# A mixer, scan, attention and experts block: one table for Exp and Ln on ScalarE, and bias add with row minimum in one VectorE operation for each head

## The chip, the cores and the metric

The kernel runs on one core of a Trainium2 chip. The metric is the device time of one execution in microseconds. The core has five engines that each work through a queue of their own in order: TensorE (PE; its weight loads are listed as PEld), VectorE (DVE), ScalarE (ACT), GpSimd (POOL), and SyncE (SP), which starts the transfers here. They are tied together by semaphores: an instruction that waits holds back all that stands behind it in its queue.

## The reference, cut to what matters

The input is `x`, 32 sequences of 128 tokens with 128 features. Four layers follow each other: a mixture of 8 experts (`mix`), a selective scan over 256 channels with 16 states (`pre` and `scan`), attention with 16 heads and one extra "null" key (`att`), and a second mixture of 15 experts (`ffn`). The parts that the change touches are these:

```
delta = softplus(dt @ dt_proj_w + dt_proj_b)            # pre: Exp, then Ln
h     = exp(delta * A) * h + delta * B * u              # scan, 16 states
u     = silu(conv(...));  res = silu(...)               # pre
sim   = q @ [null_k, k].T * scale + [null_bias, attn_bias]
sim   = where(causal, neg, sim); sim = where(mask, sim, neg)
attn  = softmax(sim)                                    # over 129 keys
out   = layernorm((attn @ [null_v, v]) @ Wo)
```

## The kernel before, in words

The 32 sequences are worked in 8 groups of 4 (`g` = 0 to 7), 512 tokens at a time. The five stages of a group are split into small items (`pre.sp/3` is item `sp` of stage `pre` of group 3), and a table of 1347 items, `ORDER`, says in which sequence they are issued. Every engine walks the same table and issues its own part of each item, so the table sets the order of each queue. Neighbouring groups overlap: while group `g` is in its scan, group `g - 1` is in attention, `g - 2` in its experts and `g + 1` in the first mixture.

- `pre.d` and `pre.sp` make `delta`. PE writes two halves into PSUM banks, VectorE adds a bias and clamps (L1092, twice), ScalarE takes Exp (L791) and Ln (L793) of the first half and then of the second, and VectorE combines each half with PSUM again (L1097, twice). The PSUM banks come free with these.
- `scan.a`, `scan.h` and `scan.r` do a state each: decay = Exp on ScalarE (L814), the recurrence on VectorE (L1116, two halves), the readout on VectorE (L1122). GpSimd makes the drive before (L657) and sums after (L667).
- `att.S0` to `att.S3` are the scores of the four sequences of a group. PE writes four banks of four heads each (L1399); VectorE adds `bias` into `sc` (L1158, 128x512 for each bank), and takes the row maximum with negated sign over 129 columns (L1130, 128x516 for each bank). The 129th column holds the null score, which ScalarE copies there (L859). `att.P` on ScalarE is Exp with the row maximum as bias and the row sum as second output (L865, 16 heads).
- ScalarE holds one set of function tables at a time. Where the next function is not in it, an ACT_TABLE_LOAD stands before the instruction. `preload_act_table_set` asks for a set by name: once at the start (L679) and once after each `pre.r1` (L776). Silu (L767, L774) is not in the set of Exp and Ln.
- Four PSUM banks (`work`) are handed round in the table's order; PE waits for a bank until its last user has read it. For a score bank that is VectorE's bias add (`released`).
- `set.last` prepares what attention and the experts need: GpSimd puts NEG above the diagonal of `bias` (L642), VectorE forms the null key and three bf16 parts of two rows, ScalarE copies PSUM.

Of the kernel before, what the change touches and what calls it, by code (L numbers as in the profile page):

```python
# [59 lines left out]
class WorkBanks:  # L60
# [11 lines left out]
    set.mix mix.xT/0 mix.lgA/0 mix.router/0 mix.cwA/0 mix.m0/0 mix.m1/0 mix.m2/0 mix.m3/0 mix.m4/0 mix.xT/1 mix.moe/0  # L72
    mix.xy/0 set.scan mix.norm/0 mix.lgA/1 mix.xnT/0 mix.router/1 pre.u0/0 pre.u1/0 pre.su0/0 pre.su1/0 set.last
    pre.bc/0 mix.cwA/1 scan.rows/0 pre.d/0 pre.sp/0 pre.du/0 scan.b0/0 scan.b1/0 mix.m0/1 mix.m1/1 scan.c0/0 scan.b2/0
    scan.a0/0 scan.h0/0 scan.skip/0 scan.r0/0 pre.r0/0 mix.m2/1 scan.c1/0 scan.b3/0 scan.a1/0 scan.h1/0 scan.r1/0
    scan.b4/0 mix.m3/1 scan.a2/0 mix.m4/1 scan.h2/0 scan.a3/0 scan.c2/0 scan.r2/0 scan.h3/0 mix.moe/1 mix.xy/1
    mix.norm/1 scan.b5/0 scan.c3/0 scan.r3/0 pre.r1/0 scan.a4/0 scan.c4/0 scan.h4/0 scan.b6/0 scan.r4/0 scan.b7/0
    scan.a5/0 scan.h5/0 mix.xnT/1 scan.c5/0 scan.a6/0 scan.r5/0 scan.c6/0 scan.h6/0 mix.xT/2 scan.r6/0 scan.b8/0
    scan.a7/0 scan.b9/0 scan.c7/0 scan.h7/0 scan.r7/0 scan.a8/0 scan.h8/0 pre.u0/1 scan.a9/0 scan.b10/0 scan.c8/0
    scan.r8/0 scan.h9/0 mix.lgA/2 scan.a10/0 scan.c9/0 mix.router/2 pre.su0/1 pre.u1/1 mix.cwA/2 scan.r9/0 scan.b11/0  # L80
    pre.su1/1 scan.b12/0 scan.h10/0 pre.r0/1 scan.c10/0 scan.r10/0 mix.m0/2 scan.a11/0 scan.b13/0 scan.h11/0
    scan.a12/0 scan.c11/0 scan.h12/0 pre.bc/1 scan.a13/0 scan.r11/0 pre.d/1 scan.c12/0 scan.b14/0 scan.r12/0
    scan.h13/0 scan.c13/0 scan.b15/0 scan.r13/0 scan.a14/0 scan.c14/0 scan.h14/0 scan.r14/0 scan.a15/0 scan.c15/0
    scan.h15/0 scan.r15/0 pre.sp/1 mix.m1/2 scan.c0/1 scan.a0/1 att.end/0 pre.du/1 mix.m2/2 scan.rows/1 att.op/0
    scan.skip/1 scan.b0/1 scan.b1/1 att.norm/0 scan.h0/1 pre.r1/1 scan.r0/1 scan.b2/1 mix.m3/2 att.xn2T/0 scan.a1/1
    att.q0/0 scan.b3/1 scan.c1/1 scan.h1/1 scan.r1/1 att.mask/0 att.q1/0 att.q2/0 att.q3/0 scan.a2/1 att.q4/0
# [5 lines left out]
    scan.b10/1 scan.a8/1 att.P3/0 scan.h8/1 scan.a9/1 scan.r8/1 scan.h9/1 pre.u0/2 scan.c9/1 scan.a10/1 scan.b11/1
    scan.r9/1 pre.u1/2 pre.su0/2 scan.b12/1 scan.h10/1 pre.su1/2 scan.c10/1 scan.a11/1 scan.r10/1 mix.cwA/3 scan.h11/1
    scan.a12/1 scan.h12/1 att.V1/0 scan.c11/1 scan.b13/1 att.N3/0 pre.bc/2 scan.a13/1 scan.r11/1 pre.d/2 scan.c12/1
    scan.h13/1 pre.sp/2 scan.b14/1 scan.rows/2 att.W1/0 scan.r12/1 mix.m0/3 scan.a14/1 mix.m1/3 scan.b15/1 scan.c13/1
    att.T2/0 scan.r13/1 scan.h14/1 att.V2/0 scan.a15/1 scan.c14/1 scan.r14/1 scan.h15/1 pre.r0/2 att.W2/0 scan.c15/1
    scan.r15/1 pre.r1/2 pre.du/2 mix.m2/3 mix.m3/3 att.end/1 att.mask/1 att.T3/0 scan.b0/2 scan.a0/2 scan.h0/2
    att.V3/0 scan.skip/2 att.op/1 scan.b1/2 att.norm/1 att.W3/0 scan.c0/2 scan.a1/2 att.xn2T/1 ffn.norm/0 scan.b2/2
    scan.r0/2 scan.h1/2 att.q0/1 att.q1/1 scan.b3/2 att.q2/1 ffn.xfT/0 att.q3/1 scan.a2/2 scan.c1/2 ffn.lgD/0 att.q4/1
    scan.h2/2 ffn.z15/0 ffn.router/0 scan.r1/2 scan.a3/2 att.q5/1 att.q6/1 att.q7/1 mix.m4/3 scan.h3/2 mix.xT/4  # L100
    att.k/1 att.v/1 att.S0/1 scan.c2/2 ffn.cwD/0 scan.r2/2 scan.a4/2 scan.b4/2 att.S1/1 ffn.acc-1/0 ffn.e0/0 scan.c3/2
    scan.b5/2 scan.r3/2 att.P0/1 scan.h4/2 mix.moe/3 scan.a5/2 scan.c4/2 ffn.e1/0 mix.xy/3 att.N0/1 scan.r4/2 ffn.e2/0
    ffn.e3/0 scan.h5/2 att.P1/1 ffn.e4/0 ffn.e5/0 scan.c5/2 mix.norm/3 att.T0/1 scan.a6/2 att.V0/1 scan.b6/2 att.N1/1
    scan.r5/2 scan.b7/2 scan.h6/2 att.S2/1 scan.c6/2 scan.a7/2 mix.xnT/3 scan.b8/2 att.T1/1 scan.r6/2 att.S3/1
    ffn.e6/0 att.P2/1 att.W0/1 scan.h7/2 scan.b9/2 scan.c7/2 ffn.e7/0 ffn.e8/0 scan.r7/2 ffn.e9/0 scan.b10/2 scan.c8/2
    scan.a8/2 att.P3/1 scan.h8/2 ffn.e10/0 scan.r8/2 mix.lgA/4 ffn.e11/0 mix.router/4 scan.a9/2 pre.u0/3 ffn.e12/0
    att.N2/1 scan.c9/2 pre.su0/3 scan.h9/2 scan.b11/2 att.V1/1 scan.r9/2 mix.cwA/4 scan.a10/2 ffn.e13/0 scan.h10/2
    scan.b12/2 scan.c10/2 pre.u1/3 scan.r10/2 scan.a11/2 scan.h11/2 pre.su1/3 mix.m0/4 scan.c11/2 scan.r11/2 pre.bc/3
# [168 lines left out]
def mixture_block_kernel(nc, A, out):  # L277
# [6 lines left out]
    with ExitStack() as ctx:  # L284
# [1219 lines left out]
```

## Time and profile before

| | us |
|---|---|
| median of 3 runs | 1177.56 |
| lowest, highest | 1175.41, 1177.67 |
| the profiled execution | 1176.46 |
| its span, first to last instruction | 1174.3 |
| busy in the span: PE, DVE, ACT, POOL | 968.9, 924.6, 767.4, 736.6 |

The profiled execution is 2.2 us longer than its span. A row of instructions gives line, engine, operation, tiles and shapes, count, then busy time with the mean length of one in ns, then the idle time of the engine in front of them and what ended it. Lengths of neighbours overlap a little on VectorE and ScalarE, so what an instruction costs its queue is read from start to start.

### The profile page before, as it was taken

The numbers are of one execution on the slowest core, as the hardware profiler recorded it, in microseconds if no ns is written. First come the engines' busy times: TensorE is split into PE (matmuls) and PEld (weight loads), VectorE is DVE, ScalarE is ACT, GpSimd is POOL, SyncE is SP. The second block draws the span as 40 slices with busy tenths as digits, with TensorE's granted clock in tenths as the row PEclk, the third lists the DMA queues.
The fourth block names the chain that finished last, engine by engine and source line by source line (L and its number), as shares of the span: only waits on it lengthen the run. The fifth ranks groups of instructions, "written<-read, shape, count | busy, mean of one in ns | idle before, by whom it ended". The sixth has DMA issues, their size and how long they took to land. (4 is left out here: it accounts for less than half of the span.)

```text
span 1174.3 us, 17078 instructions
## 1 busy us (share of the span) xinstructions
PE 968.9 (83%) x5420; PEld 612.9 (52%) x5420; DVE 924.6 (79%) x1689; ACT 767.4 (65%) x1993; POOL 736.6 (63%) x318
## 2 busy tenths in 40 slices
PE   4874768668899879988998889979988888779988
PEld 2522225424566546654575457545664656546756
DVE  2548878788899799987898799978997788966424
ACT  1365467778677767776776877776777677546720
POOL 1138876788396766786486757975678758951300
PEclk9866758788999899998999999989999999989989
DMA  6221111011123113311122112311232112302113
GB/s 159 62 64 50 40 54 40 28 45 33 45 82 109 47 47 99 102 46 51 53 81 82 58 45 83 100 64 48 61 94 83 44 60 71 101 12 83 55 32 122
DMA packets 64127, 77.29 MB, mean 66 GB/s; under 512 B 13574, under 2 KB 31918, under 8 KB 64038
## 3 DMA queue, kind: packets, MB, share of 16 engines
q1 hardware_dynamic: 64038, 76.20, 21.5%
q8 instruction: 44, 0.72, 0.3%
q14 instruction: 45, 0.37, 0.1%
HBM read 73.58 MB, written 2.61 MB: 65 GB/s over the span
## 5 line engine op out<-in xcount | busy, mean ns | idle before, releaser
L667 POOL TENSOR_TENSOR y_sum<-y_sum,chain 128x1024 f32<-128x1024 f32 x128 | 303.4, 2370 | 197.3 <-DVE chain L1122 187.3
L657 POOL TENSOR_TENSOR chain<-du,b_wide 128x1024 f32<-128x1024 f32 x128 | 306.4, 2402 | 42.7 <-DVE du L1104 34.7
L1116 DVE TENSOR_TENSOR_SCAN chain<-decay,chain 128x512 f32<-128x512 f32 x256 | 297.6, 1205 | 20.1 <-ACT decay L814 10.3
L865 ACT ACTIVATE sc<-sc,neg_max 128x129 f32<-128x129 f32 x512 | 197.8, 389 | 15.2 <-DVE neg_max L1130 15.2
L814 ACT ACTIVATE decay<-delta,a_neg 128x508 f32<-128x508 f32 x256 | 169.1, 684 | 57.9 <-DVE chain L1116 57.5
L673 POOL TENSOR_TENSOR sc<-sc,den 128x2048 f32<-128x2048 f32 x32 | 116.3, 3638 | 94.3 <-DVE den L1167 94.3
L1433 PEld LDWEIGHTS ffn_sum<-f_w,fh 128*128 128x128 f32 x960 | 128.3, 198 | 83.4 <-DVE fh L1189 42.1
L1122 DVE TENSOR_TENSOR chain<-chain,c_wide 128x1024 f32<-128x1024 f32 x128 | 154.9, 1210 | 13.3 <-PE c_wide L1354 12.0
L1433 PE MATMUL ffn_sum<-f_w,fh 128*128 128x128 f32 x960 | 134.3, 285 | 14.8 <-DVE fh L1189 14.6
L1189 DVE SCALAR_TENSOR_TENSOR fh<-work,f_nb,cw_wide 128x512 f32<-128x512 f32 x120 | 88.0, 742 | 57.6 <-PE work L1273 44.8
L1273 PE MATMUL work<-xf_t,f_w 128*128 128x512 f32 x240 | 130.8, 629 | 0.5 <-DVE sc L1158 0.5
L1354 PE MATMUL c_wide<-bc,sel_bc 96*128 96x512 bf16 x128 | 54.5, 426 | 61.1 <-DVE chain L1122 61.0
L865 ACT ACTIVATION_READ_ACCUMULATOR sc<-sc,neg_max 128x1 f32 x512 | 96.2, 188 | 0.0
L1158 DVE TENSOR_TENSOR sc<-work,bias 128x512 f32<-128x512 f32 x128 | 84.7, 683 | 12.5 <-PE work L1399 12.3
L874 ACT ACTIVATE p_t<-work 128x512 f32<-128x512 f32 x128 | 67.8, 598 | 29.5 <-PE work L1410 29.4
L1130 DVE TENSOR_REDUCE neg_max<-sc 128x4 f32<-128x516 f32 x128 | 84.5, 681 | 0.0
L1427 PE MATMUL work<-w_o,o_t 128*128 128x128 f32 x512 | 71.8, 300 | 9.9 <-ACT o_t L882 5.9
L1410 PE MATMUL work<-ident,sc 128*128 128x128 f32 x512 | 68.7, 284 | 13.1 <-DVE sc L1158 4.6
L1427 PEld LDWEIGHTS work<-w_o,o_t 128*128 128x128 f32 x512 | 69.1, 214 | 19.5 <-ACT o_t L882 5.9
L1419 PE MATMUL work<-p_t,v_a 128*64 128x512 f32 x256 | 67.9, 648 | 6.4 <-DVE delta L1097 5.1
L1410 PEld LDWEIGHTS work<-ident,sc 128*128 128x128 f32 x512 | 59.2, 146 | 22.9 <-DVE sc L1158 7.2
L1273 PE MATMUL work<-x2n_t,w_q 128*128 128x512 f32 x128 | 64.6, 630 | 7.8 <-ACT x2n_t L825 6.7
(218 smaller groups left out, 1528.0 us busy)
## 6 DMA issues: line engine op xcount, KB each, us to landing
b_wide<-b_dram SPq DMA_DIRECT2D x128, 256.0 KB, 3.2
cw_wide<-cw_dram SPq DMA_DIRECT2D x120, 256.0 KB, 3.6
x_n<-in_x_dram SPq DMA_DIRECT2D x8, 256.0 KB, 3.9
out_dram<-x_n SPq DMA_DIRECT2D x8, 256.0 KB, 2.2
f_w<-in_L_ffn_eW_dram SPq DMA_DIRECT2D x2, 960.0 KB
bias<-in_fside_16xSxS_dram SPq DMA_DIRECT2D x4, 256.0 KB
w_q<-in_L_cond_Wq_dram SPq DMA_DIRECT2D x1, 512.0 KB
w_o<-in_L_cond_Wo_dram SPq DMA_DIRECT2D x1, 512.0 KB
```

The costliest lines, as they stand in the source:

```text
L657: pool.tensor_tensor(slot.rearrange("p (h t) -> p h t", h=2), du[:], b_wide[:, k % 4, :].unsqueeze(1).to_broadcast([P, 2, T]), ALU.mult).t ...
L667: pool.tensor_tensor(y_sum[:], y_sum[:], chain_slot(s, g), ALU.add).then_inc(*pool_scan.done(f"y{s}", g))
L673: pool.tensor_tensor(p, p, den[:, b % 2, :].unsqueeze(2).to_broadcast([P, NH, P]), ALU.mult).then_inc(*pool_att.done(f"pn_{b}", g))
L814: act.activation(decay[h][:].rearrange("p (b l) -> p b l", b=GB)[:, :, 1:], delta[:, g % 2, h, :].rearrange("p (b l) -> p b l", b=GB)[:, : ...
L865: ins = act.activation(sc[:, s, h, :], sc[:, s, h, :], ACT.Exp, bias=neg_max[:, s, h:h + 1], accum_out=den[:, s, h:h + 1])
L1116: dve.tensor_tensor_scan(half, decay[h][:], half, 0.0, ALU.mult, ALU.add).then_inc(*dve_scan.done(f"state{s}_{h}", g))
L1122: dve.tensor_tensor(halves, halves, c_wide[:].unsqueeze(1).to_broadcast([P, 2, T]), ALU.mult).then_inc(*dve_scan.done(f"read{s}", g))
L1189: dve.scalar_tensor_tensor(out=fh[:, e % 3, :], in0=out_of(f"z{e}")[:], scalar=f_nb1[:, e:e + 1], in1=cw_wide[:, e % 3, :], op0=ALU.max, o ...
L1273: return pe.matmul(o[:], lhsT, rhs, start=True, stop=True)
L1410: ins = pe.transpose(seq(o, j), sc[:, b % 2, 4 * i + j, 0:P], ident[:])
L1427: ins = pe.matmul(o[:, 0:P], o_t[:, k, :], w_o[:, k, :], start=(k == 0), stop=(k == 7))
L1433: ins = pe.matmul(seq(ffn_sum, b), seq(hidden, b), weights, start=False, stop=stop, skip_group_check=True)
```

## The change

- `ORDER` is another table of the same 1347 items.
- ScalarE's program keeps note of whether Silu ran since the last load, and asks for the set with Exp and Ln before every Exp or Ln that follows one; the preload at the start and after `pre.r1` are gone.
- All scores are kept with turned sign: `k`, the null weights, `bias` and the mask are negated, and Exp uses scale -1. `set.last` gets a ScalarE copy of `bias` (128x2048) with scale -1, for which GpSimd's select now waits.
- In place of L1158 and L1130, `tensor_tensor_reduce` adds the bias, keeps the result in `sc`, and takes the row minimum together with the null score in one call for each head. The semaphore still comes once for each bank of four heads, now behind its fourth. `att.P` waits for the fourth bank and for the null copy.

```diff
-    set.mix mix.xT/0 mix.lgA/0 mix.router/0 mix.cwA/0 mix.m0/0 mix.m1/0 mix.m2/0 mix.m3/0 mix.m4/0 mix.xT/1 mix.moe/0
+    set.mix mix.xT/0 mix.lgA/0 mix.router/0 mix.cwA/0 mix.m0/0 mix.m1/0 mix.m2/0 mix.m3/0 mix.m4/0 mix.moe/0 set.scan
...
-            act.preload_act_table_set("natural_log_exp_and_others")
+            table = {"silu": None}
+
+            def exp_and_ln():
+
+                if table["silu"] is not False:
+                    act.preload_act_table_set("natural_log_exp_and_others")
+                table["silu"] = False
...
+                if part == "last":
+                    act.activation(bias[:], bias[:], copy, scale=-1.0).then_inc(*act_set.done("bias"))
...
-                    if h == 1:
-                        act.preload_act_table_set("natural_log_exp_and_others")
...
                 elif item == "sp":
+                    exp_and_ln()
...
-                    pool.wait_ge(*all_loaded("last"))
-                    pool.affine_select(out=bias[:], in_=bias[:], compare_op=ALU.is_ge, fill=NEG, base=0,
+                    pool.wait_ge(*act_set.at("bias"))
+                    pool.affine_select(out=bias[:], in_=bias[:], compare_op=ALU.is_ge, fill=-NEG, base=0,
...
-                    act.activation(k_t[:], out_of("k")[:], copy).then_inc(*act_att.done("k", g))
+                    act.activation(k_t[:], out_of("k")[:], copy, scale=-1.0).then_inc(*act_att.done("k", g))
...
-                    act.wait_ge(*dve_att.at(f"mx3_{b}", g))
+                    exp_and_ln()
+                    act.wait_ge(*act_att.at(f"nc_{b}", g))
+                    act.wait_ge(*dve_att.at(f"s3_{b}", g))
                     for h in range(NH):
                         ins = act.activation(sc[:, s, h, :], sc[:, s, h, :], ACT.Exp, bias=neg_max[:, s, h:h + 1],
-                                             accum_out=den[:, s, h:h + 1])
+                                             scale=-1.0, accum_out=den[:, s, h:h + 1])
...
-            def maxima(b, s, i, g):
-
-                dve.wait_ge(*dve_att.at(f"s{i}_{b}", g))
-                if i == 0:
-                    dve.wait_ge(*act_att.at(f"nc_{b}", g))
-                dve.tensor_reduce(neg_max[:, s, 4 * i:4 * i + 4], sc[:, s, 4 * i:4 * i + 4, :], AX.X, ALU.max,
-                                  negate=True).then_inc(*dve_att.done(f"mx{i}_{b}", g))
...
-                        dve.tensor_tensor(sc[:, s, 4 * i:4 * i + 4, 0:P],
-                                          out_of(f"s{i}_{b}")[:].rearrange("p (h j) -> p h j", h=4),
-                                          bias[:, 4 * i:4 * i + 4, :], ALU.add).then_inc(*dve_att.done(f"s{i}_{b}", g))
-                        if i:
-                            maxima(b, s, i - 1, g)
-                    maxima(b, s, 3, g)
+                        if i == 0:
+                            dve.wait_ge(*act_att.at("null", g))
+                        for h in range(4 * i, 4 * i + 4):
+                            ins = dve.tensor_tensor_reduce(out=sc[:, s, h, 0:P], in0=out_of(f"s{i}_{b}")[:, (h % 4) * P:(h % 4 + 1) * P],
+                                                           in1=bias[:, h, :], scale=1.0, scalar=s_null[:, b, h:h + 1],
+                                                           op0=ALU.add, op1=ALU.min, accum_out=neg_max[:, s, h:h + 1])
+                        ins.then_inc(*dve_att.done(f"s{i}_{b}", g))
```

VectorE's queue at the first score block of the program (`att.S0/0`) stood so before; `chain` is a scan state, `sc` the scores, `neg_max` the row maxima.

```order
L1122 TENSOR_TENSOR chain<-chain,c_wide 128x1024
L1158 TENSOR_TENSOR sc<-work,bias 128x4x128 x2
L1130 TENSOR_REDUCE neg_max<-sc 128x4
L1158 TENSOR_TENSOR sc<-work,bias 128x4x128
L1130 TENSOR_REDUCE neg_max<-sc 128x4
L1158 TENSOR_TENSOR sc<-work,bias 128x4x128
L1130 TENSOR_REDUCE neg_max<-sc 128x4 x2
```

It stands so now; the first two and the last of the sixteen heads are shown.

```order
L1140 TENSOR_TENSOR chain<-chain,c_wide 128x1024
L1171 ISA sc,neg_max<-work,bias,s_null 128x128
L1171 ISA neg_max 128x1
L1171 ISA sc,neg_max<-work,bias,s_null 128x128
L1171 ISA neg_max 128x1
...
L1171 ISA sc,neg_max<-work,bias,s_null 128x128
L1171 ISA neg_max 128x1
L1134 SCALAR_TENSOR_TENSOR chain<-decay,chain 128x512 x2
```

Eight instructions of 512 columns became 32: a head is one instruction of 128 columns and a second one of one column that stores the minimum. Nothing else of VectorE stands between the heads of a block.

ScalarE's queue at `pre.sp` of group 4 stood so before; `delta` is the softplus, `a_n` and `p_t` are copies of other stages.

```order
L874 ACTIVATE p_t<-work 128x512 x4
L814 ACTIVATE decay<-delta,a_neg 128x4x127 x2
L791 ACTIVATE delta<-delta 128x512
L793 ACT_TABLE_LOAD
L793 ACTIVATE delta<-delta 128x512
L791 ACT_TABLE_LOAD
L791 ACTIVATE delta<-delta 128x512
L793 ACT_TABLE_LOAD
L793 ACTIVATE delta<-delta 128x512
L889 ACTIVATE a_n<-work 128x128
```

It stands so now, for the same group.

```order
L828 ACTIVATE decay<-delta,a_neg 128x4x127 x2
L891 ACTIVATE p_t<-work 128x512 x4
L804 ACTIVATE delta<-delta 128x512
L806 ACTIVATE delta<-delta 128x512
L804 ACTIVATE delta<-delta 128x512
L806 ACTIVATE delta<-delta 128x512
L906 ACTIVATE a_n<-work 128x128
```

Three loads are gone. Over the program ScalarE's queue has 75 table loads before and 42 now.

At the start, ScalarE's queue from the first load for Silu to the softplus of group 0 stood so before (`u_c` is the Silu of the convolution).

```order
L767 ACT_TABLE_LOAD
L767 ACTIVATE u_c<-work,cols 128x512 x2
L706 ACTIVATE out_t<-work 128x256
L710 ACTIVATE sc<-work 128x15
L781 ACTIVATE bc<-work 96x512
```

It stands so now.

```order
L713 ACTIVATE bias<-bias 128x2048
L716 ACTIVATE out_t<-work 128x256
L720 ACTIVATE sc<-work 128x15
L780 ACT_TABLE_LOAD
L780 ACTIVATE u_c<-work,cols 128x512 x2
L793 ACTIVATE bc<-work 96x512
```

The copies of `set.last` moved ahead of the load and of both Silus.

## Rows read from the trace of the kernel before

**Rows 1.** The page: busy time of each engine (share of the span), instructions

```profile
PE 968.9 (83%) x5420; PEld 612.9 (52%) x5420; DVE 924.6 (79%) x1689; ACT 767.4 (65%) x1993; POOL 736.6 (63%) x318
```

**Rows 2.** Stretches: us; PE, PEld, DVE, ACT, POOL busy; clock, DMA, GB/s

```profile
300.00:1043.50 743.50, 646.51 (x3826) 420.02 (x3825) 651.12 (x1129) 531.76 (x1429) 540.48 (x218) 0.96 0.22 68
1043.50:1174.30 130.80, 117.07 (x749) 82.30 (x748) 57.82 (x153) 54.80 (x192) 14.36 (x4) 0.96 0.21 68
```

**Rows 3.** VectorE's waits, 100 to 1043 us: total us, times, longest

```profile
DVE delta L1097 <- ACT delta L793: 22.2, 11, 3.1
```

**Rows 4.** PE's wait of the same stretch for VectorE's readouts

```profile
PE c_wide L1354 <- DVE chain L1122: 59.1, 28, 7.3
```

**Rows 5.** Groups by line and form, ScalarE's table loads: those before Ln

```profile
L793 ACT ACT_TABLE_LOAD x16 | 20.5, 1283 | 0.3
```

**Rows 6.** Timeline, VectorE around a softplus: start, us, operation [idle before]

```profile
391.33 1.34 DVE L1092 TENSOR_SCALAR delta<-work,cols 128x512 f32<-128x512 f32 x2
...
396.46 0.75 DVE L1097 SCALAR_TENSOR_TENSOR delta<-work,cols,delta 128x512 f32<-128x512 f32 x1 [0.48 <-ACT delta L793]
400.35 0.75 DVE L1097 SCALAR_TENSOR_TENSOR delta<-work,cols,delta 128x512 f32<-128x512 f32 x1 [3.13 <-ACT delta L793]
```

**Rows 7.** Timeline, ScalarE, the softplus of the last group

```profile
902.30 0.63 ACT L791 ACTIVATE delta<-delta 128x512 f32<-128x512 f32 x1 [1.38 <-DVE delta L1092]
902.95 1.28 ACT L793 ACT_TABLE_LOAD   x1
904.24 0.63 ACT L793 ACTIVATE delta<-delta 128x512 f32<-128x512 f32 x1
...
908.13 0.63 ACT L793 ACTIVATE delta<-delta 128x512 f32<-128x512 f32 x1
```

**Rows 8.** Timeline, VectorE, one score block and the two operations behind it

```profile
1070.06 1.29 DVE L1158 TENSOR_TENSOR sc<-work,bias 128x512 f32<-128x512 f32 x2 [0.25 <-PE work L1399]
1071.26 0.68 DVE L1130 TENSOR_REDUCE neg_max<-sc 128x4 f32<-128x516 f32 x1
...
1073.65 1.28 DVE L1130 TENSOR_REDUCE neg_max<-sc 128x4 f32<-128x516 f32 x2
1074.84 1.40 DVE L1189 SCALAR_TENSOR_TENSOR fh<-work,f_nb,cw_wide 128x512 f32<-128x512 f32 x2
```

**Rows 9.** Groups by line and form, VectorE: count, busy us, mean ns

```profile
L1122 DVE TENSOR_TENSOR chain<-chain,c_wide 128x1024 f32<-128x1024 f32 x128 | 154.9, 1210 | 13.3 <-PE c_wide L1354 12.0
...
L1158 DVE TENSOR_TENSOR sc<-work,bias 128x512 f32<-128x512 f32 x128 | 84.7, 683 | 12.5 <-PE work L1399 12.3
...
L1000 DVE TENSOR_SCALAR y_n<-y_n,mv_mix,rstd_mix 128x128 f32<-128x128 f32 x32 | 10.4, 386 | 11.6 <-ACT rstd_mix L719 5.8 <-POOL x_n L647 5.8
...
L993 DVE BATCH_NORM_AGGREGATE mv_att<-stats_att 128x2 f32<-128x6 f32 x32 | 3.0, 156 | 0.3
```

**Rows 10.** Timeline, VectorE, short operations in pairs

```profile
1061.79 0.08 DVE L1023 MATCH_VALUE_LOAD rest_ffn<-top_ffn,pr_ffn 128x8 f32 x1
1061.86 0.17 DVE L1023 MATCH_REPLACE8 rest_ffn<-top_ffn,pr_ffn 128x24 f32<-128x24 f32 x1
1061.94 0.08 DVE L1023 MATCH_VALUE_LOAD rest_ffn<-top_ffn,pr_ffn 128x8 f32 x1
```

**Rows 11.** Timeline, ScalarE, from the first Silus to the first softplus

```profile
55.83 0.69 ACT L767 ACTIVATE u_c<-work,cols 128x512 f32<-128x512 f32 x1 [2.75 <-PE work L1325]
...
59.81 0.18 ACT L710 ACTIVATE sc<-work 128x15 f32<-128x15 f32 x1 [3.02 <-PE work L1250]
...
67.81 1.28 ACT L791 ACT_TABLE_LOAD   x1
...
74.92 0.63 ACT L793 ACTIVATE delta<-delta 128x512 f32<-128x512 f32 x1
```

**Rows 12.** Timeline, PE, the product that follows the Silus

```profile
60.81 3.74 PE L1336 MATMUL work<-u_c,xp_t 128*104 128x512 f32 x4 [0.37 <-DVE eb_s L982]
```

**Rows 13.** Timeline, VectorE, the last operation of its set-up

```profile
60.48 0.28 DVE L982 TENSOR_TENSOR eb_s<-work,sc 15x128 f32<-15x128 f32 x1 [4.57 <-PE work L1255]
```

More of the change, by code:

```diff
@@ L82 @@
[L82 to L86, printed above, removed]
@@ L92 @@
[L92 to L96, printed above, removed]
@@ L192 @@
-    ffn.e11/7 ffn.e12/7 ffn.e13/7 ffn.e14/7 ffn.acc14/7 ffn.fin/7
+    set.mix mix.xT/0 mix.lgA/0 mix.router/0 mix.cwA/0 mix.m0/0 mix.m1/0 mix.m2/0 mix.m3/0 mix.m4/0 mix.moe/0 set.scan
+    mix.xy/0 mix.norm/0 mix.xT/1 mix.xnT/0 mix.lgA/1 mix.router/1 pre.u0/0 pre.u1/0 set.last pre.su0/0 pre.su1/0
+    pre.bc/0 pre.d/0 pre.sp/0 scan.rows/0 pre.du/0 mix.cwA/1 mix.m0/1 mix.m1/1 scan.skip/0 scan.b0/0 scan.a0/0
+    scan.c0/0 scan.b1/0 scan.h0/0 scan.b2/0 scan.a1/0 scan.r0/0 scan.h1/0 scan.b3/0 scan.a2/0 pre.r0/0 scan.c1/0
@@ new lines @@
+    mix.cwA/2 pre.su1/1 scan.r9/0 scan.h10/0 scan.c10/0 scan.r10/0 mix.m0/2 scan.b12/0 scan.a11/0 scan.h11/0 mix.m1/2
+    scan.b13/0 scan.c11/0 scan.r11/0 scan.a12/0 pre.bc/1 scan.b14/0 scan.h12/0 scan.c12/0 scan.r12/0 scan.b15/0
+    pre.r1/1 scan.a13/0 pre.d/1 scan.c13/0 scan.h13/0 scan.a14/0 scan.rows/1 scan.r13/0 scan.c14/0 scan.h14/0
+    scan.a15/0 scan.r14/0 scan.h15/0 scan.c15/0 scan.r15/0 pre.sp/1 mix.m2/2 att.end/0 scan.a0/1 pre.du/1 att.mask/0
+    scan.b0/1 mix.m3/2 att.op/0 att.norm/0 scan.h0/1 scan.b1/1 scan.skip/1 scan.c0/1 scan.r0/1 mix.m4/2 att.xn2T/0
@@ new lines @@
+    att.N3/0 pre.r0/2 scan.h14/1 pre.r1/2 mix.m3/3 mix.m4/3 scan.c14/1 scan.a15/1 scan.r14/1 att.T2/0 scan.rows/2
+    scan.c15/1 att.mask/1 att.V2/0 scan.h15/1 scan.r15/1 att.end/1 att.T3/0 scan.a0/2 pre.du/2 scan.skip/2 att.W2/0
+    att.op/1 att.V3/0 att.norm/1 att.W3/0 att.xn2T/1 scan.b0/2 ffn.norm/0 att.q0/1 scan.c0/2 scan.h0/2 ffn.xfT/0
+    scan.b1/2 mix.xT/4 ffn.lgD/0 ffn.router/0 att.q1/1 att.q2/1 scan.a1/2 att.q3/1 att.q4/1 att.q5/1 scan.r0/2
+    att.q6/1 ffn.cwD/0 scan.h1/2 scan.b2/2 scan.a2/2 scan.b3/2 scan.c1/2 mix.lgA/4 scan.r1/2 att.q7/1 scan.b4/2
@@ new lines @@
+    scan.r14/3 att.T2/2 ffn.acc14/1 scan.c15/3 scan.h15/3 pre.d/4 scan.r15/3 pre.sp/4 scan.rows/4 pre.du/4 att.W1/2
+    att.end/3 scan.b0/4 scan.a0/4 att.N3/2 att.V2/2 mix.m1/5 att.mask/3 ffn.fin/1 scan.h0/4 mix.m2/5 att.W2/2
+    scan.b1/4 scan.skip/4 att.op/3 att.T3/2 scan.c0/4 att.norm/3 scan.a1/4 att.V3/2 scan.r0/4 att.xn2T/3 att.W3/2
+    scan.h1/4 scan.c1/4 ffn.norm/2 att.q0/3 scan.b2/4 att.q1/3 scan.r1/4 scan.b3/4 mix.m3/5 scan.a2/4 scan.b4/4
+    mix.m4/5 ffn.xfT/2 att.q2/3 scan.h2/4 ffn.lgD/2 scan.a3/4 scan.c2/4 scan.h3/4 att.q3/3 att.q4/3 att.q5/3
@@ new lines @@
+    scan.a14/4 scan.h14/4 mix.m1/6 scan.c14/4 scan.a15/4 scan.rows/5 scan.r14/4 scan.h15/4 ffn.acc14/2 att.V2/3
+    att.T3/3 scan.c15/4 scan.r15/4 mix.m2/6 ffn.fin/2 att.end/4 pre.r1/5 pre.du/5 att.W2/3 scan.b0/5 mix.m3/6 att.op/4
+    scan.a0/5 att.V3/3 scan.b1/5 scan.h0/5 scan.c0/5 scan.a1/5 att.W3/3 att.norm/4 scan.skip/5 scan.b2/5 att.xn2T/4
+    ffn.norm/3 mix.m4/6 scan.r0/5 att.q0/4 scan.h1/5 ffn.xfT/3 scan.b3/5 att.q1/4 scan.a2/5 scan.h2/5 att.q2/4
+    scan.a3/5 ffn.lgD/3 scan.c1/5 ffn.router/3 att.q3/4 mix.xT/7 att.q4/4 scan.r1/5 att.mask/4 att.q5/4 att.q6/4
@@ L251 @@
     "att": {"end": ["yg"], "op": ["x2"], "norm": NORM_V,
-            **{f"S{b}": [f"s0_{b}"] + [f"{w}_{b}" for i in (1, 2, 3) for w in (f"s{i}", f"mx{i - 1}")] + [f"mx3_{b}"]
+            **{f"S{b}": [f"s{i}_{b}" for i in range(4)]
                for b in range(GB)},
```

228 lines of the change are left out of this document (112 added, 116 removed).

## The prediction

> **What bounds the kernel now.** I began with the busy times of the page. PE leads with 83% of the span and VectorE has 79% [rows 1], but both are means over a start, a body and an end, so the windows came next. From 300 to 1043.5 us PE and VectorE are both busy for 87% (646.5 and 651.1 of 743.5 us) at a granted clock of 0.96, so neither can be filled much further [rows 2]. From 1043.5 on only the last group's attention and two rounds of experts are left: PE works 117 of 130.8 us and VectorE 58 [rows 2]. So the end is PE's, and the body is read from the waits.
>
> There PE's largest wait is for VectorE's readout of the scan state before (59.1 us) [rows 4], which says that in the body PE is kept waiting by VectorE more than the other way. VectorE's own largest wait is the one for ScalarE's softplus: 22.2 us in 11 waits, up to 3.1 us each [rows 3]. I therefore take VectorE's queue as the bound of the body: work added to it lengthens the body, a wait taken out of it shortens it, as long as PE can follow.
>
> **The tables.** A load takes 1283 ns on ScalarE [rows 5]. The queue has 75 before and 42 now: 33 fewer, 42 us of ScalarE's 767. Most of that is free time on an engine that is busy for 65% [rows 1], so I count a load only where VectorE waits behind it. That place is the softplus: after VectorE's clamps of 1.34 us together it waits 0.48 us for the first half and 3.13 us for the second [rows 6]. ScalarE shows why: Exp at 902.30, load, Ln at 904.24, load, Exp, load, Ln at 908.13, so a half costs 2 x 0.63 us of work and up to two loads of 1.28 us between [rows 7]. Without the three loads the first half is out 1.3 us after its clamp and the second 1.3 us later. In the new order VectorE has one readout (1.2 us [rows 9]) between the clamps and the first combine in five of the seven groups of the body, and more in the other two. Clamp one ends at 0.7, clamp two at 1.3, the readout at 2.5; the first half is out at 2.0 and the second at 3.3, while VectorE would ask for it at 3.1. About 0.4 us of wait with the semaphore, times seven groups, is 2.8 of the 22.2 us: a gain of 19.4 us. I keep 17.5, since some of VectorE's time there will be met by the next wait, that for PE's products. This is the largest term.
>
> On the price of a load the Trainium skill ("ScalarE: Activation LUTs", What ACT_TABLE_LOAD costs) says more: 1283 ns and about 1380 ns of draining, some 2.66 us for each switch. Here the load begins at 902.95 and the next function at 904.24 [rows 7], so the second half of that price is not in this trace; by the page three loads would cost 8 us, more than the whole stretch shows between the two ends.
>
> **The scores.** A block of 16 heads takes VectorE from 1070.06 to 1074.84, 4.78 us, or 0.299 us a head [rows 8]. The trace has no `tensor_tensor_reduce`, so I build its price. The slope between 1024 and 512 columns is (1210 - 683) / 512 = 1.03 ns a column [rows 9]. Eight operations of about 512 columns in 4.78 us are 0.598 us each from start to start [rows 8], so the part that does not depend on columns is 0.598 - 0.53 = 0.065 us, and 128 columns cost 0.197 us. The new operation also reads a column as a starting value. The two operations with such a column that follow the block take 1.40 us together against 1.29 for two without [rows 8], about 0.06 us each. Storing the minimum is an instruction of one column. The nearest rows are the short pairs in which the second instruction uses what the first left in the engine: load and replace start every 0.15 us, 0.075 each with 8 and 24 columns [rows 10], so 0.06 for one. That is 0.197 + 0.06 + 0.06 = 0.32 us a head and 5.13 us a block, 0.35 more than before. 28 blocks lie in the body: +10 us.
>
> The ends of this price: if the column and the store both hide behind the stream, a head costs 0.197 us and the body wins 28 x 1.63 = 46 us; if nothing overlaps, as in the slowest operation of 128 columns (0.386) and the longest of the very short ones (0.156) [rows 9], a head costs 0.54 us and the body loses 28 x 3.9 = 109 us. I take 0.32, since the pairs are the nearest rows.
>
> Here a rule of the Trainium skill speaks against the change: "Vector Engine (DVE) Microarchitecture Reference", 5.2, gives about 75 ns for each instruction on top of its columns, for programs of several micro-operations too. By that a head would be an estimated 0.133 + 0.075 + 0.06 + 0.075 = 0.343 us, 5.5 us a block, +20 us in place of +10; the total would be near 1180 instead of 1170. The row above shows 0.065 for streams of 512 columns and 0.075 for the pairs of short ones, so the trace supports both; this result is one of the rivals.
>
> **Banks, start and end.** A score bank comes free with its bias add: at 0.7, 1.3, 2.5 and 3.7 us after the block's start before, and at 1.3, 2.6, 3.8 and 5.1 now. PE's next user of each bank, and the readout product that stands behind it in PE's queue, can be 0.6 to 1.4 us later. In the body I count +3 us for 28 blocks, a tenth of a microsecond each, since PE is rarely at the bank already: VectorE is the later of the two. At the end the blocks lie nearer to PE's path: two to three blocks of 0.35 us, +1 us.
>
> At the start ScalarE's two Silus of group 0 now stand behind the last copy of the set-up, which ends at 59.99 [rows 11]; with the load (1.28) and both Silus (0.69 each, a little overlapped) they end at 62.6, and PE's product starts then and not at 60.81 [rows 12]: +1.8. The softplus gives back more. Its first load ran at 67.81 with the clamped values due at 68.5, and its last Ln ended at 75.55 [rows 11]. Now one load stands in front, hidden behind the clamp, and four functions of 0.63 us end near 71.1: -4.4. Net -2.6. The negated copy of `bias` has four times the columns of a function of 0.63 us [rows 7], so under 2.5 us; GpSimd's select and VectorE's set-up behind it come that much later. VectorE then waits 4.57 us for PE's last transposition of the set-up anyway [rows 13], so I cost it at nothing; without this cover it is +2.5. The signs in other copies and in Exp's scale change no shape: nothing.
>
> **The order.** Every queue is reordered. No row of before prices that; with 92 us of VectorE's time idle in the body it can win or lose some 10 us. I take nothing and put it into the range.
>
> **The sum.** Against the profiled execution: 1176.5 - 17.5 + 10 + 3 + 1 - 2.6 = 1170.4. The median of the runs is 1.1 us above that execution. I say 1170.
>
> **The rivals.**
> - *Heads nearer to 0.34 us* (the rule above; by rows, if the store shows its whole 0.08 us [rows 10]): 1170 + 10 = 1180. For it: the pairs' 0.075. Against: 0.065 for the streams.
> - *Dear heads, slower than before.* One mechanism: the store can't enter until the stream has left the engine, so each head pays 0.283 us (0.683 less 384 columns) plus the column and 0.08 to 0.156 us, some 0.45 us. A block is then 7.2 us, +2.4, times 28 is +68 instead of +10: 1228. All other terms of the sum are -16, so the kernel is slower than before from 16 / 448 = 0.036 us above 0.299, a head of 0.335 us. Against: the pairs of rows 10 do overlap.
> - *The wait changes its place.* With the softplus in time, PE at 87% is next, and PE holds its place for score banks that come 0.6 to 1.4 us later. If a third of the 1.4 us shows in 28 blocks (+13 in place of +3) and a third of the softplus gain is met by PE's products, 1170 + 10 + 6 = 1186. For it: PE's busy share. Against: PE's 59 us of waiting for readouts, which shrink with VectorE's.
> - *Cheap heads.* The column or the store hides: 0.26 us a head, 4.15 us a block, -18 instead of +10: 1142.
>
> **Chances.** Forecast 0.42 (its own range 1161 to 1178), heads of 0.34 us 0.16, dear heads 0.09, the wait elsewhere 0.18, cheap heads 0.15. A change under 0.2%, 2.4 us, can't be told from none here. Faster takes nine tenths of the forecast, all cheap heads and a little of the rest: 0.55. No change takes parts of the forecast, of the 0.34 us heads and of the moved wait: 0.13. Slower is what remains: 0.32. The range of eight in ten reaches down to 1146, which leaves out the lower half of the cheap heads, and up to 1200, which leaves out most of the dear ones.
>
> **What would show it.** Right: 42 loads; VectorE's waits for ScalarE's softplus under 5 us in all; blocks of 5.1 us with starts 0.32 us apart from head to head; the body (start of scan to the last product of scan and gate) shorter by about 4 us and the end no longer than 132. Wrong: heads over 0.335 us; a VectorE that loses the softplus waits but shows them again before PE's products or the decays; or PE's waits for the scores growing past 20 us.

## The result and the profile after

The changed kernel takes 1112.76 us (median of 4 runs, 1110.42 to 1113.86) against 1177.12 for the one before: a ratio of 0.945 [0.944, 0.947], 64 us less (in brackets, here and below, the 95% interval of the ratio to the kernel before). I had said 1170, at least 1146. The sign was right, the size was not, and 1112.76 lies below the range.

The page of the kernel after, busy time of each engine, answers to [rows 1]. The busy times fall little (VectorE by 21 us, ScalarE by 43), the span by 63: most of the time came out of waits.

```profile
PE 942.8 (85%) x5420; PEld 598.7 (54%) x5420; DVE 903.9 (81%) x2457; ACT 723.9 (65%) x1961; POOL 732.6 (66%) x318
```

I cut the span where VectorE starts `du` of group 0 (the scan begins) and where it starts the last product of scan and gate. That gives a start, a body and an end: 76.4, 967.1 and 130.8 us before, 79.2, 904.4 and 127.6 after. So 62.7 of 63.1 us lie in the body. One stretch each, the body of before and then of after (us; PE, PEld, DVE, ACT, POOL busy; clock, DMA, GB/s):

```profile
76.40:1043.50 967.10, 801.46 (x4486) 503.56 (x4486) 836.45 (x1419) 687.49 (x1757) 715.98 (x291) 0.92 0.21 63
```

```profile
79.20:983.60 904.40, 780.50 (x4514) 491.43 (x4512) 817.65 (x2093) 646.72 (x1731) 711.91 (x291) 0.95 0.23 68
```

VectorE's idle time in the body went from 967.1 - 836.5 = 130.7 to 86.8 us (-43.9), its work from 836.5 to 817.7 (-18.8). The middle and the end as [rows 2] had them: both engines are now busy for 91% of the middle.

```profile
300.00:983.60 683.60, 620.94 (x3788) 405.22 (x3786) 624.42 (x1668) 496.25 (x1394) 535.78 (x217) 0.98 0.25 75
983.60:1111.20 127.60, 110.79 (x724) 78.92 (x724) 55.98 (x249) 52.99 (x187) 14.41 (x4) 0.98 0.22 67
```

VectorE's wait for the softplus [rows 3] is gone but for 0.7 us: the combine's group by line has 1.0 us of idle time before it. PE's wait for VectorE's readouts [rows 4], shown at its product `c_wide`, which the next readout uses, fell from 59.1 to 41.6 us (second fence, 100 to 983 us).

```profile
L1115 DVE SCALAR_TENSOR_TENSOR delta<-work,cols,delta 128x512 f32<-128x512 f32 x16 | 11.6, 742 | 1.0 <-ACT delta L806 0.7
```

```profile
PE c_wide L1365 <- DVE chain L1140: 41.6, 21, 6.7
```

ScalarE's table loads by line, for [rows 5]: 42, none before Ln, and of the same length. Then the softplus of the last group, for [rows 7]: four functions in a row, 2.5 us in place of 6.5.

```profile
L684 ACT ACT_TABLE_LOAD x21 | 26.9, 1283 | 0.4
L788 ACT ACT_TABLE_LOAD x11 | 14.1, 1283 | 0.2
L780 ACT ACT_TABLE_LOAD x9 | 11.5, 1283 | 0.2
L706 ACT ACT_TABLE_LOAD x1 | 1.3, 1283 | 4.2 <-POOL ones L637 4.2
```

```profile
868.28 0.63 ACT L804 ACTIVATE delta<-delta 128x512 f32<-128x512 f32 x1 [2.83 <-DVE delta L1110]
868.94 0.63 ACT L806 ACTIVATE delta<-delta 128x512 f32<-128x512 f32 x1
869.48 0.61 ACT L804 ACTIVATE delta<-delta 128x512 f32<-128x512 f32 x1
870.12 0.63 ACT L806 ACTIVATE delta<-delta 128x512 f32<-128x512 f32 x1
```

Heads of a score block on VectorE, for [rows 8]: a readout starts 0.27 us after its main operation, and the next main operation starts in the same moment. So the readout adds nothing that the rows show; no run leaves it out. A head takes 0.272 us from start to start, a block 4.35 us against 4.78.

```profile
1004.67 0.35 DVE L1171 CUSTOM_DVE_ANT_0 sc<-work,bias,s_null 128x128 f32<-128x128 f32 x1
1004.94 0.08 DVE L1171 DVE_READ_ACCUMULATOR2_ANT neg_max<- 128x1 f32 x1
1004.94 0.35 DVE L1171 CUSTOM_DVE_ANT_0 sc<-work,bias,s_null 128x128 f32<-128x128 f32 x1
1005.21 0.08 DVE L1171 DVE_READ_ACCUMULATOR2_ANT neg_max<- 128x1 f32 x1
```

At the start ScalarE's negated copy of the bias runs at 52.63 (1.89 us) and delays nothing: with the new order and tables but without this copy the scan begins at 79.5, with it at 79.2. But PE waits 6.56 us for the input of group 1 (timeline of PE): its load is issued by the item `mix.xT/1`, which the new table has behind `set.scan` and so behind the set-up's loads in SP's queue. SP issues it at 37.2 us; before, it had issued it at 6.5, and PE made the same product at 33.5 us.

```profile
48.07 1.09 PE L1275 MATMUL work<-ident,x_n 128*128 128x128 f32 x4 [6.56 <-DMA x_n<-in_x_dram]
```

### The profile page after: what moved, and what is told of

It is laid out like the page before. It is cut to its first block and busy times, and to the rows that moved or that the text cites. A ratio compares the mean times of both kernels' runs of the same rounds, so it can differ in the third digit from the quotient of the medians.

```text
span 1111.2 us, 17815 instructions
## 1 busy us (share of the span) xinstructions
PE 942.8 (85%) x5420; PEld 598.7 (54%) x5420; DVE 903.9 (81%) x2457; ACT 723.9 (65%) x1961; POOL 732.6 (66%) x318
## 5 line engine op out<-in xcount | busy, mean ns | idle before, releaser
L657 POOL TENSOR_TENSOR chain<-du,b_wide 128x1024 f32<-128x1024 f32 x128 | 305.5, 2398 | 43.6 <-DVE du L1122 37.2
L1134 DVE TENSOR_TENSOR_SCAN chain<-decay,chain 128x512 f32<-128x512 f32 x256 | 297.4, 1203 | 14.3 <-POOL chain L657 12.0
L1444 PEld LDWEIGHTS ffn_sum<-f_w,fh 128*128 128x128 f32 x960 | 125.9, 195 | 73.1 <-issue 41.6
L1171 DVE CUSTOM_DVE_ANT_0 sc<-work,bias,s_null 128x128 f32<-128x128 f32 x512 | 141.2, 346 | 15.2 <-PE work L1410 15.0
L1444 PE MATMUL ffn_sum<-f_w,fh 128*128 128x128 f32 x960 | 131.6, 281 | 9.1 <-DVE fh L1200 8.8
L1284 PE MATMUL work<-xf_t,f_w 128*128 128x512 f32 x240 | 127.1, 614 | 6.5 <-DVE neg_max L1171 4.4
L1365 PE MATMUL c_wide<-bc,sel_bc 96*128 96x512 bf16 x128 | 52.0, 406 | 46.4 <-DVE chain L1140 45.4
L891 ACT ACTIVATE p_t<-work 128x512 f32<-128x512 f32 x128 | 66.9, 597 | 15.4 <-PE work L1421 15.3
L1410 PEld LDWEIGHTS work<-k_t,q_t 64*128 64x128 f32 x1024 | 71.8, 197 | 1.8
L1438 PE MATMUL work<-w_o,o_t 128*128 128x128 f32 x512 | 64.8, 280 | 8.1 <-ACT o_t L899 6.4
L1410 PE MATMUL work<-k_t,q_t 64*128 64x128 f32 x1024 | 71.6, 281 | 0.0
L1438 PEld LDWEIGHTS work<-w_o,o_t 128*128 128x128 f32 x512 | 61.3, 195 | 18.8 <-ACT o_t L899 7.7
L1430 PE MATMUL work<-p_t,v_a 128*64 128x512 f32 x256 | 64.8, 618 | 4.4 <-ACT p_t L891 1.5
```

The source lines that it names most:

```text
L657: pool.tensor_tensor(slot.rearrange("p (h t) -> p h t", h=2), du[:], b_wide[:, k % 4, :].unsqueeze(1).to_broadcast([P, 2, T]), ALU.mult).t ...
L1134: dve.tensor_tensor_scan(half, decay[h][:], half, 0.0, ALU.mult, ALU.add).then_inc(*dve_scan.done(f"state{s}_{h}", g))
L1171: ins = dve.tensor_tensor_reduce(out=sc[:, s, h, 0:P], in0=out_of(f"s{i}_{b}")[:, (h % 4) * P:(h % 4 + 1) * P], in1=bias[:, h, :], scale=1 ...
L1284: return pe.matmul(o[:], lhsT, rhs, start=True, stop=True)
L1410: last.append(pe.matmul(o[:, j * P:(j + 1) * P], q_t[r:r + 64, head_at(4 * quad + j) // 2, tok], k_t[r:r + 64, tok], start=False, stop=(j ...
L1438: ins = pe.matmul(o[:, 0:P], o_t[:, k, :], w_o[:, k, :], start=(k == 0), stop=(k == 7))
```

## The experiments

**All eight combinations.** Six kernels between before and after take one or two of the three parts: the order, the scores and ScalarE's function tables. "Old tables" is the kernel after with `exp_and_ln()` emptied and the two old preloads put back; "old scores" is the kernel before with `exp_and_ln()` put in. The edit of the order is the text of `ORDER` alone.

> The kernel before with nothing changed but the table ORDER, which is that of the kernel after. Theory A, the three parts each carry a share and add up (heads of 0.272 us in place of 0.299 give 28 x 0.43 = 12 us, the softplus waits about 20, and what is left of the 64 us, some 30, is the order): about 1148 us, 1140 to 1156. Rival B, nearly all of it is the order: 1115 to 1130. Rival C, nearly all of it is the code on ScalarE and VectorE: 1170 to 1177. Rival D, the order only fits the new code, and the old code in it runs into waits: 1178 or more.

> The kernel after with the ORDER of the kernel before: both code parts (tables and scores), old order. Theory A: 1177 - 12 - 20 = 1145 us, 1138 to 1152. Rival B (the order does it): 1165 or more. Rival C (the code does it): 1112 to 1122. Rival D agrees with A here.

> The kernel before with only the new table scheme (old order, old score operations, no turned signs). Theory A: 1157 us (1152 to 1162), VectorE's waits for the softplus under 5 us in place of 22. Rival B: 1172 to 1177, since the wait saved there comes back at PE's products. Rival C, the tables are the whole: under 1130.

> The kernel before with only the new scores (turned signs, one call for each head, copy of the bias); old order, old table scheme. Theory A: 1165 us (1161 to 1169): 32 blocks 0.43 us shorter, 28 of them in the body, the rest of VectorE unchanged. Rival B: 1173 to 1177, the saved time shows as waits for PE's scores. Rival C, the scores are the whole, since the banks and the exponentials that follow come earlier: under 1130.

> The kernel before with the new ORDER and the new table scheme, old score operations. After the first four runs theory E: the tables are worth about 38 us in either order, and the new order suffers with the old scores because VectorE's row maximum waits 19 us for ScalarE's copy of the null score. By E: 1188.6 - 38 = 1150 us (1144 to 1156), and the wait for the null copy still 15 to 20 us. Rival F: the order suffered from table loads in front of that copy, so with the new tables the wait goes too: 1130 to 1138.

> The kernel after with the old table scheme: new ORDER, new scores. By E the wait of 19 us is gone and VectorE's work is 13 us less than in the order alone, so 1188.6 - 19 - 13, and 6 back for the copy of the bias at the start: about 1160 us (1150 to 1166). Rival F: the scores gain nothing in this order either, 1185 or more (they cost 6 us in the old one).

| order, scores | old tables | new tables |
|---|---|---|
| old, old | 1175.7 | 1137.8, 0.969 [0.966, 0.972] |
| old, new | 1181.7, 1.005 [1.003, 1.006] | 1147.2, 0.975 [0.973, 0.978] |
| new, old | 1188.6, 1.011 [1.008, 1.013] | 1149.6, 0.978 [0.975, 0.980] |
| new, new | 1158.0, 0.985 [0.982, 0.988] | 1112.8, 0.945 [0.944, 0.947] |

The tables are worth 34 to 45 us wherever they stand. The order and the scores each make the kernel slower alone (by 13 and 6 us) and gain only together: with the new tables the order costs 12 us under the old scores and gains 34 under the new. Theory A (parts that add up) fell, and so did B and C: the tables alone came out at 1137.8, below A's range and above C's, and the scores alone at 1181.7, above the ranges of all three. D held, and E's 1150 and 1160 were met (1149.6 and 1158.0).

*Tables alone.* The body is 31.0 us shorter, all of it VectorE's idle time: 130.7 to 99.5, of which 22.2 are the softplus and 9 are other waits that shrank with it, for instance the one for `c_wide` from 12.0 to 8.7. The start is 5.7 us shorter:

```profile
70.70:1006.80 936.10, 788.05 (x4486) 499.42 (x4486) 836.62 (x1419) 644.20 (x1724) 716.14 (x291) 0.93 0.21 65
```

*Scores alone.* In the body VectorE works 13.6 us less and idles 9.3 us more, so only 4.3 remain. Its waits show where the time went: those for PE's products at `fh` (the experts' hidden layer) and at `sc` grew from 8.8 to 14.3 and from 5.5 to 10.3 us. And the copy of the bias costs 5.4 us at the start: in the old order it comes late, and VectorE's set-up waits for the select behind it.

The body of this kernel, then the two waits in the body of before:

```profile
81.80:1044.60 962.80, 795.64 (x4486) 496.39 (x4486) 822.81 (x2093) 686.41 (x1757) 715.91 (x291) 0.93 0.20 63
```

```profile
DVE fh L1189 <- PE work L1273: 8.8, 19, 1.3
DVE sc L1158 <- PE work L1399: 5.5, 11, 2.1
```

And with the new scores:

```profile
DVE fh L1200 <- PE work L1284: 14.3, 22, 1.4
...
DVE q_t L975 <- POOL bias L642: 11.6, 1, 11.6
DVE sc L1171 <- PE work L1410: 10.3, 13, 2.2
```

*Order alone.* VectorE's waits in the body have a row that the kernel before doesn't have at all: the row maximum waits for the null score that ScalarE copies into the 129th column, eight times.

```profile
DVE delta L1097 <- ACT delta L793: 20.1, 10, 3.1
DVE neg_max L1130 <- ACT sc L859: 19.3, 8, 3.7
```

The timeline shows one: VectorE asks at 457.8, and ScalarE reaches the copy at 459.54, behind 16 exponentials of the block before.

```profile
459.87 0.69 DVE L1130 TENSOR_REDUCE neg_max<-sc 128x4 f32<-128x516 f32 x1 [2.11 <-ACT sc L859]
```

```profile
459.16 0.39 ACT L865 ACTIVATE sc<-sc,neg_max 128x129 f32<-128x129 f32 x1
459.45 0.19 ACT L865 ACTIVATION_READ_ACCUMULATOR sc<-sc,neg_max 128x1 f32 x1
459.54 0.22 ACT L859 ACTIVATE sc<-s_null 128x16 f32<-128x16 f32 x1
```

The two tables say why. The old one has `att.S1` ahead of `att.P0` and `att.S3` ahead of `att.P2` in every group. The new one turns five of the first pairs (groups 0, 2, 3, 5, 6) and three of the second (1, 4, 6): eight places. With the new scores VectorE doesn't wait for that copy; only `att.P` on ScalarE itself does.

**The null wait taken away without the new operation.** Row maximum over 128 columns, the null score through one more operation:

```diff
-                dve.tensor_reduce(neg_max[:, s, 4 * i:4 * i + 4], sc[:, s, 4 * i:4 * i + 4, :], AX.X, ALU.max,
+                dve.tensor_reduce(neg_max[:, s, 4 * i:4 * i + 4], sc[:, s, 4 * i:4 * i + 4, 0:P], AX.X, ALU.max,
...
+                    dve.scalar_tensor_tensor(neg_max[:, s, :], s_null[:, b, :], -1.0, neg_max[:, s, :],
+                                             ALU.mult, ALU.min).then_inc(*dve_att.done(f"mn_{b}", g))
```

> As order_tables, but the row maximum is taken over 128 columns and the null score enters through one more VectorE operation of 128x16 behind the block; only ScalarE waits for the null copy then. By E the wait of 15 to 20 us goes and 32 operations of some 0.15 us come: order_tables minus 10 to 15 us, about 1137; what is left to the kernel after (1113) is the work of the maximum, 13 + 5 us. Rival F: within 4 us of order_tables, since the wait is followed at once by another one.

1140.5 us, 0.969 [0.966, 0.973], 9 less than with the wait, where I had expected 10 to 15. The bodies with the wait and without it:

```profile
79.50:1017.50 938.00, 791.28 (x4514) 501.53 (x4512) 828.44 (x1420) 648.08 (x1731) 712.44 (x291) 0.94 0.21 65
```

```profile
78.50:1009.70 931.20, 784.81 (x4514) 496.20 (x4512) 842.21 (x1448) 648.13 (x1731) 712.31 (x291) 0.94 0.21 66
```

VectorE's idle time falls from 109.6 to 89.0 us, by the 20 of the wait, and its busy time grows by 13.8 us.

The added operation counts 16.2 us, a mean of 507 ns against the 0.15 us that I had put down, but the mean misleads. In 19 of 32 places it is 0.18 us long. The other 13 are 0.28 to 2.29 us long, and each began while an instruction of GpSimd ran and ended 0.03 us behind the end of that one. Below are the group by line and one such pair, ending at 194.39 and 194.36:

```profile
L1179 DVE SCALAR_TENSOR_TENSOR neg_max<-s_null,neg_max 128x16 f32<-128x16 f32 x32 | 16.2, 507 | 4.3 <-DVE neg_max L1143 0.9
```

```profile
192.61 1.78 DVE L1179 SCALAR_TENSOR_TENSOR neg_max<-s_null,neg_max 128x16 f32<-128x16 f32 x1
```

```profile
192.01 2.35 POOL L667 TENSOR_TENSOR y_sum<-y_sum,chain 128x1024 f32<-128x1024 f32 x1
```

So the operation itself costs 32 x 0.18 = 5.6 us, and 10.6 us are VectorE being held up. The 28 us that are left to the kernel after are therefore not all work of the maximum: in the body VectorE is busy for 24.6 us less there (842.2 to 817.7), which includes this hold-up, and idle for 2.3 us less.

**The eight exchanges.** Only the eight items `att.S1` or `att.S3` are moved, ahead of their `att.P` in the new table or behind it in the old one.

> New ORDER and new tables with the old score operations (1149.6 us), with the same eight items moved ahead again. If VectorE's wait for the null copy (20 us in 9 waits) comes from those eight places, it goes, and the time is 1149.6 less 12 to 20: 1130 to 1138. Rival: the copy is late for another reason, and the wait stays: 1146 or more.

> The kernel after, with only eight items of its ORDER moved: att.S1 ahead of att.P0 again in groups 0, 2, 3, 5 and 6, att.S3 ahead of att.P2 in groups 1, 4 and 6, as in the old ORDER. If these eight exchanges are what the new order gains with the new code (34 us: 1147.2 against 1112.8), the time goes back to 1135 or more. Rival G: the exchanges only did harm with the old code and gain nothing by themselves; the gain lies in the rest of the table: 1110 to 1118.

> The old ORDER with new tables, new scores and the late copy of the bias (1139.2 us), with the same eight items moved the other way, behind their exponentials. If the exchanges carry the gain of the order: 1120 or less. Rival G: 1134 to 1143.

With old scores and new tables in the new order 1139.8 us, 0.969 [0.967, 0.971], just above the 1130 to 1138 that I had expected: the null wait fell from 20.2 us to 1.9, and 10 of the 18 us reached the end. So these places are its cause, and without them the order costs 2 us under the old scores (1137.8 in the old one). In the kernel after the same move costs 19.5 us: 1132.2, 0.962 [0.960, 0.964], a little under the 1135 of the first theory and far from G's 1118. VectorE's idle time in the body grows by 15 us, 10 of them in these two waits for PE's products (kernel after first, then moved back):

```profile
DVE fh L1200 <- PE work L1284: 9.8, 16, 1.3
DVE sc L1171 <- PE work L1410: 5.9, 10, 1.0
```

```profile
DVE fh L1198 <- PE work L1282: 18.2, 20, 5.8
DVE sc L1169 <- PE work L1408: 7.7, 11, 2.5
```

In the old table the exchange gains nothing: 1147.0 us (1138.8 to 1150.0), 0.974 [0.969, 0.978], from 1139.2, above both ranges that I had named. So the eight places carry 19 of the order's 34 us, but only among the rest of the new table; the other 15 us I can't put to places. Why PE's products come later with the eight items moved back was not traced.

**Loads put back into the softplus.** In the kernel with the tables alone:

```diff
+                        if h:
+                            act.preload_act_table_set("natural_log_exp_and_others")
                         act.wait_ge(*dve_pre.at(f"cl{h}", g))
...
+                        act.preload_act_table_set("natural_log_exp_and_others")
                         act.activation(delta[:, g % 2, h, :], delta[:, g % 2, h, :], ACT.Ln, bias=1.0)
```

> The kernel with the new tables alone (1137.8 us, 40 loads), with three loads put back into each softplus (64 loads): before the first Ln, the second Exp and the second Ln, as before. The other 11 loads stay away. If the softplus's waits are what the tables were worth, its 22.2 us in the body and 5.7 us at the start come back: 1137.8 + 28 = 1166 us (1161 to 1170), VectorE's wait for the softplus at 20 us or more. Rival: the loads before the decays of the scan carry the larger part: 1144 to 1154. Other rival: whatever stands behind a load on ScalarE is late, and all 38 us come back: 1173 or more.

1172.1 us, 0.996 [0.994, 0.998]: 34 of the 38 us come back, between the first theory and the last. VectorE's wait is the old one (27.8 us over the whole, 22.2 in the body), but the body grows by 28.0 us: other waits, such as those for `c_wide` (8.7 to 10.7), grow with it. The 11 other loads that the new tables drop are left with the remaining 4 us.

```profile
DVE delta L1113 <- ACT delta L806: 27.8, 13, 3.1
```

**The start.** The copy of the bias moved behind the last set-up copy, and the wait to the first score block:

```diff
-                dve.wait_ge(consts, BIAS)
...
+                        if (g, b, i) == (0, 0, 0):
+                            dve.wait_ge(consts, BIAS)
```

> New tables and new scores in the old ORDER (1147.2 us), with VectorE's wait for the selected bias moved from its set-up to the first score block and ScalarE's negated copy of the bias behind its last set-up copy. The scan begins at 77.4 us there and at 70.7 with the tables alone, so by that the copy costs 6.7 us and this kernel comes to 1141 us (1138 to 1143): then cheap heads alone are worth nothing or a little less than nothing in the old order. Rival: the loss comes from the heads themselves in the body (banks that come free later), and the start gives nothing: 1145 to 1148. Other rival: the late start hid a gain of 12 us by the heads: under 1132.

In the old order 1139.2 us, 0.968 [0.965, 0.972], 8 less, with the scan beginning at 70.1. Against the tables alone (1137.8) cheap heads then gain nothing: VectorE's work is 9.0 us less in the body (827.6 against 836.6), the body 2.8.

> The kernel after with the first 29 items of the old ORDER in their old sequence (the set that both tables have in front of the scan of group 0 is the same), VectorE's wait for the selected bias moved from its set-up to the first score block, and ScalarE's negated copy of the bias behind its last set-up copy. The scan begins at 70.7 us in the kernel with the tables alone and at 79.2 in the kernel after. If the start is a term of its own, the whole gains about 7 us: 1106 us (1102 to 1109). Rival: the scan of group 0 then waits for group 1's first mixture, which the new start had put off, and the time is given back: 1110 to 1116.

In the new order with the old first 29 items 1106.2 us, 0.941 [0.938, 0.945], and once more 1107.3, 0.941 [0.937, 0.944]: the scan begins at 70.8, the body stays at 905.2 (904.4 in the kernel after), and next to nothing is given back.

**A constant in place of the column.** In the kernel with the early start:

```diff
-   in1=bias[:, h, :], scale=1.0, scalar=s_null[:, b, h:h + 1],
+   in1=bias[:, h, :], scale=1.0, scalar=0.0,
```

> The kernel with the early start, in which each head's minimum starts from the constant 0 and not from a column of null scores (the row extreme is then the smaller of 0 and the scores; the null score is no longer part of the shift). If the column is read beside the stream, a head stays at 0.272 us and the time at 1106 (1103 to 1109). If it costs the 0.06 us that I had put down for it, a head is 0.21 us, a block 3.4 us, and 28 blocks give up to 27 us: 1080 to 1100, as far as PE follows.

1092.0 us, 0.928 [0.925, 0.931], the fastest version; it leaves the null score out of the shift that Exp subtracts. The heads start 0.211 us apart:

```profile
1007.82 0.08 DVE L1169 DVE_READ_ACCUMULATOR2_ANT neg_max<- 128x1 f32 x1
1007.82 0.29 DVE L1169 CUSTOM_DVE_ANT_0 sc<-work,bias 128x128 f32<-128x128 f32 x1
1008.03 0.08 DVE L1169 DVE_READ_ACCUMULATOR2_ANT neg_max<- 128x1 f32 x1
```

So the column costs 0.061 us a head. Between the profiled executions, early start first, VectorE's work in the body falls by 27.4 us (817.5 to 790.0) and the body by 9.9 (902.4 to 892.5): the rest went into waits, those for `fh` from 9.1 to 14.8 us, and PE is busy for 87% of the span.

```profile
70.50:972.90 902.40, 778.98 (x4513) 490.59 (x4512) 817.45 (x2091) 646.39 (x1730) 711.70 (x291) 0.95 0.22 68
```

```profile
70.20:962.70 892.50, 781.09 (x4510) 493.07 (x4510) 790.02 (x2093) 645.69 (x1730) 711.55 (x291) 0.95 0.22 69
```

The first of these two was the fastest of its four executions (1102.7 against a median of 1107.3). By the medians 15.3 us came out, so the share that reached the end is 10 to 15 of 27 us.

## Why the prediction was wrong

- **The order: "I take nothing", plus or minus 10.** This step failed most: with the new code the order gave 34.4 us (1147.2 to 1112.8). I priced the table as a part by itself and put it at nothing for want of a row. It isn't a part by itself: under the old scores it costs 12 us, so its worth differs by 46 us between the two versions of the scores. Which order is good depends on who waits for whom, and the score edit took VectorE out of the wait for ScalarE's null copy; taking that wait out of this order, in two ways, gave 9 and 10 us. That could be read blind: the diff drops the wait for `nc` from VectorE's queue, and the table turns `S` and `P` in eight places. Of the 34 us, 19 hang on these places, where the old scores would wait; the cause of the other 15 stays open.
- **The scores: +10.** Wrong sign for the operation. Of the three prices the column was right (0.06 predicted, 0.061 measured), the stream a little low (0.197 against 0.211), and the store was the error: 0.06 against nothing. That is the price of "cheap heads" (0.26) at 0.272. My estimate by the Trainium skill ("Vector Engine (DVE) Microarchitecture Reference", 5.2: about 75 ns for each instruction on top of its columns) had 0.133 + 0.075 = 0.208 us for the main operation without its column, and the run with a constant agrees with 0.211; the further 0.075 that I had added for the readout is not there, since it runs beside the next head. But the rival's time didn't follow either: in the old order 9.3 of the 13.6 us that VectorE saved came back as idle time. So VectorE's queue was the bound of the body only in part: PE could not follow.
- **The tables: -17.5.** The mechanism was right and the place too, and it is what made the kernel faster in every setting, so the sign was no luck; the size was 31 us in the body. I lowered the 22.2 us of wait, since part of it would be met by the next wait. It went the other way: a late softplus makes what stands behind it late, and its loads cost 28 us where the wait names 22.2. The Trainium skill ("ScalarE: Activation LUTs", What ACT_TABLE_LOAD costs) adds about 1380 ns of draining to the 1283 of a load. The trace doesn't show it: the next function starts 1.29 us after the load's start [rows 7].
- **The start: -2.6.** It is +2.8. The -4.4 of the softplus was there (-5.7 with the tables alone). I missed SP's queue: the new table puts group 1's input behind other loads. And the copy of the bias, which I let hide, costs 5 to 7 us in the old order (the scan begins at 81.8 against 76.4 with old tables, at 77.4 against 70.1 with new ones), where VectorE's set-up does wait for the select; in the new one it hides.
- **Banks +3, end +1.** The end is 3.2 us shorter after, 2.1 longer with the new code in the old order: the new order leaves 25 fewer of PE's products for the end (724 records against 749 [rows 2], 5420 in all for both). The banks weren't measured apart; with the scores alone the waits for PE's products grew by 10 us, which cheaper heads and later banks would both do.
- **The sum.** Without the order I had -6; the new code in the old order has -28.5, mostly the tables. The order's -34.4 is the rest.

## What to carry to other kernels

A schedule and the waits that it was made for are one change: price them together, and look in the diff for a wait that disappears from an in-order queue, and then in the new order for the items that now cross where that wait forbade it. On a balanced kernel (here 87% and 87%) a saving on one engine shows only if the order lets the other one follow: 13.6 us less work gave 4.3 in the body in one order, 27.4 gave 10 to 15 of the whole in another. Where the mean of an operation is far above its usual length, the single ones say more. An item moved in such a table moves its loads in the transfer queue too.

## What the runs showed of the hardware

The readout of VectorE's accumulator (82 ns) lies wholly beside the next operation, while a starting value from a column adds 0.061 us to an operation of 128 columns. A VectorE operation of 128x16 that combines two short rows took 0.18 us, but up to 2.29 where GpSimd was at work: 13 of 32 ended 0.03 us behind GpSimd's instruction. And PE's 4500 products of the body were busy for 801 us at a granted clock of 0.92 before and 781 at 0.95 after: the denser kernel got the higher clock in the body. Whether that is cause or consequence was not tried, so a part of the gain may be the clock's.
